# Flamingo block on one core: which transfers the prologue carries, and which store each buffer waits for

**Profiler page.** One profiled execution on the slowest core, in us unless ns is written; L12 is line 12 of the kernel. 1 busy time (PEld: TensorE's weight loads), 2 busy tenths in 40 slices (PEclk: granted clock), 3 DMA queues, 4 the chain that ended last, 5 costly groups with the idle time before them and its releaser, 6 DMA issues.

```text
span 801.6 us, 12276 instructions
## 1 busy us (share of the span) xinstructions
PE 712.1 (89%) x4492; PEld 317.6 (40%) x4492; DVE 600.7 (75%) x1191; ACT 519.1 (65%) x1033; POOL 108.0 (13%) x114
## 2 busy tenths in 40 slices
PE   7999749999999999999999999999999999856950
PEld 4734313333333443444344444433445422344530
DVE  3268729999999988999898889998878974555420
ACT  3526128788788887777888877778776888530210
POOL 1222330000000100003010000020000301263460
PEclk9979759999999999999999999999999998987985
DMA  5678830100001010101031010003010541494235
GB/s 154 206 138 252 173 137 1 29 2 27 6 25 30 28 28 2 27 2 28 4 108 28 1 29 2 28 2 96 15 28 2 159 158 34 150 294 132 32 33 109
DMA packets 42807, 54.85 MB, mean 68 GB/s; under 512 B 7098, under 2 KB 33739, under 8 KB 42364
## 3 DMA queue, kind: packets, MB, share of 16 engines
q1 hardware_dynamic: 39084, 47.97, 21.4%
q0 software_dynamic: 2576, 5.25, 3.6%
q10 hardware_dynamic: 1088, 0.85, 0.5%
HBM read 35.36 MB, written 18.24 MB: 67 GB/s over the span
## 4 chain that ended last, share of the span: by engine, by line
PE 75%; DMA 6%; DVE 6%; ACT 6%; issue 3%; SPq 2%; POOL 1%; POOLq 0%; ACTq 0%
PE ps_v L1451 25%; PE ps_s L1466 16%; PE ps_a L1358 15%; PE ps_s L1309 4%; PE ps_a L1395 3%; PE ps_a L1390 3%; DVE cmax L1055 3%; DMA out<-x_in,split_own 3%; ACT region L957 2%; PE ps_a L1363 2%; PE ps_s L1332 1%; DMA q_scr<-split_own 1%; PE ps_s L1297 1%; ACT split_own L957 1%; SPq L535 1%
## 5 line engine op out<-in xcount | busy, mean ns | idle before, releaser
L1055 DVE TENSOR_REDUCE cmax<-ps_a 128x1 f32<-128x512 f32 x768 | 483.3, 682 | 82.4 <-PE ps_a L1358 77.8
L957 ACT ACTIVATE region<-ps_s 128x512 f32<-128x512 f32 (+1 forms) x543 | 289.5, 601 | 96.2 <-PE ps_s L1466 71.8
L1466 PE MATMUL ps_s<-rows 50*128 50x512 f32 (+1 forms) x807 | 289.3, 446 | 26.1 <-ACT region L957 14.9
L1358 PE MATMUL ps_a<-rows 48*128 48x512 f32 x768 | 273.6, 450 | 4.1 <-DVE cmax L1055 3.2
L1466 PEld LDWEIGHTS ps_s<-rows 50*128 50x128 f32 (+1 forms) x807 | 128.7, 183 | 138.5 <-ACT region L957 86.9
L1358 PEld LDWEIGHTS ps_a<-rows 48*128 48x128 f32 x768 | 124.5, 188 | 133.5 <-DVE cmax L1055 110.8
L957 ACT ACTIVATE split_own<-ps_s 128x512 f32<-128x512 f32 (+1 forms) x264 | 142.3, 600 | 36.1 <-PE ps_s L1466 34.8
L1451 PE MATMUL ps_v<-region 128*17 128x512 f32 (+1 forms) x1112 | 148.9, 608 | 2.1 <-ACT region L957 1.3
L1451 PE MATMUL ps_v<-split_own,region 128*17 128x512 f32 (+1 forms) x552 | 72.6, 598 | 0.8 <-ACT split_own L957 0.8
L762 POOL TENSOR_TENSOR xn_t<-split_own,att_raw 128x512 f32<-128x512 f32 (+1 forms) x8 | 10.1, 1281 | 264.6 <-DMA split_own<-inv_scr 264.6
L767 POOL TENSOR_SCALAR std<-moments 128x4 f32<-128x4 f32 x3 | 0.7, 233 | 275.4 <-DVE moments L1007 275.4
(11 more groups left out here) (164 smaller groups left out, 500.5 us busy)
## 6 DMA issues: line engine op xcount, KB each, us to landing
region<-in_ew SPq DMA_DIRECT2D x10, 1024.0 KB, 11.1
rows<-q_scr SPq DMA_DIRECT2D x32, 128.0 KB, 2.8
rows<-k_scr SPq DMA_DIRECT2D x6, 400.5 KB, 11.0
rows<-q_scr SPq DMA_DIRECT2D x32, 64.0 KB, 2.9
odd_sum<-zeros SPq DMA_DIRECT2D x1, 2048.0 KB, 13.2
out<-x SPq DMA_DIRECT2D x4, 512.0 KB, 6.1
out<-odd_sum POOLq DMA_DIRECT2D x1, 2048.0 KB, 13.1
att_raw<-pv_raw SPq DMA_DIRECT2D x60, 32.0 KB, 2.0
```

The lines of the kernel that those rows point to most:

```text
L957: act.activation(probs(s, kt)[0:keys, h, :], score_bank(s, j)[0:keys, :], ACT.Exp, scale=SCALE).then_inc(exp_done, 1)
L1055: dve.reduce_max(into[:, h % 2, h // 2, t, c:c + 1], bank, AX.X).then_inc(a_free, 1)
L1358: last = pe.matmul(bank, scores_of(q_rows[s.g][rows, h // 2, t * 128:(t + 1) * 128]), scores_of(k_rows[s.g][rows, h // 2, c * 512:(c + 1) ...
L1466: pe.matmul(score_bank(s, j)[0:keys, :], scores_of(k_rows[s.g][rows, h // 2, kt * 128:kt * 128 + keys]), scores_of(q_rows[s.g][rows, h // ...
```

**Old kernel.**

| | value |
|---|---|
| Median of three runs | 804.82 us |
| The profiled execution's own time, and its span | 804.09 us, 801.6 us |
| TensorE matmul busy | 712.1 us (89%) |
| VectorE busy | 600.7 us (75%) |
| ScalarE busy | 519.1 us (65%) |
| GpSimd busy | 108.0 us (13%) |
| Chain that ended last, by engine | PE 75%, DMA 6%, DVE 6%, ACT 6%, issue 3%, SPq 2% |
| Chain, by line, the DMA in it | out<-x_in,split_own 3%; q_scr<-split_own 1% |

**Task.**

```python
# x: 2048 x 256; ctx: 1601 keys x 192; 16 heads of 16
q = layernorm(x) @ Wq + bq;  k = ctx @ Wk + bk;  v = ctx @ Wv + bv
attn = softmax(q k^T * 0.25)                      # per head, 2048 x 1601
h = relu((attn v) @ W1 + b1);  x = x + tanh(g_xattn) * (h @ W2 + b2)
t = layernorm(x)
logits = t @ Wg + bg                              # 16 experts
p = softmax(logits over the 2048 tokens)          # per expert
vals, idx = top_k(p, 64)                          # 64 tokens per expert
y = three layers of 256 x 256 with relu, relu, none, per expert, times vals
x = x + tanh(g_ffn) * scatter_add(y at idx)
```

**Modification.** SyncE's prologue no longer issues the loads of the MLP weights (9 transfers), the zeros of `odd_sum` (2048 KB) and the relays of the keys of groups 2 and 3. These go to steps 2, 3 and 0. The stores of projections 12 and 13 come before `put_neg`. ScalarE no longer waits for the last six stores and the MLP weights in front of step 0, but for each buffer's stores in front of the first write into that buffer. TensorE and ScalarE wait for the weights at the first MLP product, and VectorE's scaling of the bias moves into step 3 (GpSimd adds that bias to `x_in` behind it). VectorE takes the statistics of the last block of x one tile at a time, between row maxima.

```diff
@@ -71,12 +71,14 @@
         + [("k", 1, c, n) for c, n in CHUNKS[1:]] + [("q", 1, 0, QB)] + [("q", m, b * QB, QB) for b in range(1, NB) for m in (0, 1)])
 NPROJ = len(PROJ)
 ON_GPSIMD = [4] + list(range(6, NPROJ))
-FIRST_Q, NORMAL_AFTER, LATE_MOMENTS = 5, 7, 6
+FIRST_Q, NORMAL_AFTER = 5, 7
+LATE_MOMENTS = {8 + 2 * t: (NB - 1, t) for t in range(QT)}
 GPSIMD_ORDER = [("inverse", 0), ("split", 4), ("inverse", 1), ("inverse", 2), ("split", 6), ("inverse", 3)] + [
     ("split", c) for c in range(7, NPROJ)]
 ON_VECTOR = [c for c in range(NPROJ) if c not in ON_GPSIMD]
 SPLIT_BUFS = 6
 SPREAD = 0.85
+SPLITS_IN = {"probs0": [12], "probs1": [13], "probs2": [14, 15], "pv_raw": [10, 11]}
 
 
 MLP_UNITS, LN_UNITS = ["w1_0", "w1_1", "w1_2", "w1_3", "w2_0", "w2_1"], ["tr0", "tr1", "lg"]
@@ -640,19 +642,18 @@
             store(4)
             relay_k(1)
             load_q(Step(1))
-            load_mlp()
-            sp.wait_ge(zeros_ready, 1)
-            sp.dma_start(odd_sum.rearrange("(p t) d -> p t d", p=128),
-                         zeros[:, :].rearrange("p (o d) -> p o d", o=1).broadcast_to([128, T // 128, D])
-                         ).then_inc(odd_zero, 16)
-            for c in range(6, 12):
+            for c in range(6, NPROJ - 2):
                 store(c)
-                if c == 9:
-                    relay_k(2)
-                    relay_k(3)
             put_neg(Step(0))
-            for c in range(12, NPROJ):
+            for c in range(NPROJ - 2, NPROJ):
                 store(c)
+
+            def zero_odd():
+
+                sp.wait_ge(zeros_ready, 1)
+                sp.dma_start(odd_sum.rearrange("(p t) d -> p t d", p=128),
+                             zeros[:, :].rearrange("p (o d) -> p o d", o=1).broadcast_to([128, T // 128, D])
+                             ).then_inc(odd_zero, 16)
 
             def load_experts(groups, upto):
 
@@ -671,6 +672,8 @@
                     spread_inverses(s)
                 if s.n0 == STEPS - 2:
                     load_experts(0, 2)
+                if s.n0 == 0:
+                    relay_k(2)
                 if s.n0 == 1:
                     for c in range(9, NPROJ):
                         sp.wait_ge(stored[c], 32)
@@ -678,6 +681,12 @@
                 if s.n0 + 2 < STEPS:
                     wait(sp, scores_ready, s.count(TILES, -TILES))
                     load_q(s.after(2))
+                if s.n0 == 0:
+                    relay_k(3)
+                if s.n0 == 2:
+                    load_mlp()
+                if s.n0 == 3:
+                    zero_odd()
                 if s.n0 >= NG and s.g == 0:
                     spread_inverses(prev)
                 if s.n0 >= 2 * NG and s.g == 0:
@@ -894,11 +903,6 @@
                         x_normal(i + 1)
                 else:
                     values(i)
-            for c in range(NPROJ - SPLIT_BUFS, NPROJ):
-                act.wait_ge(stored[c], 32)
-
-            act.wait_ge(mlp_in, 16 * LATE_LOADS)
-
             def unit(s, name):
 
                 if name == "neg":
@@ -907,6 +911,8 @@
                 ps_m = bank(s, name)
                 if name.startswith("w1_"):
                     m = int(name[3])
+                    if m == 0:
+                        act.wait_ge(mlp_in, 16 * LATE_LOADS)
                     wait(act, spare_filled, b.use(name) + 1)
                     cols = slice(0, QB) if s.n0 == STEPS else slice(int(name[4]) * QB // 2, (int(name[4]) + 1) * QB // 2)
                     act.activation(hidden[:, m, cols], ps_m[:, 0:cols.stop - cols.start], ACT.Relu,
@@ -935,6 +941,9 @@
             def pv_copy(s):
 
                 wait(act, pv_done, s.count(KT, KT))
+                if s.n0 == 0:
+                    for c in SPLITS_IN["pv_raw"]:
+                        act.wait_ge(stored[c], 32)
                 if s.n0 >= 2:
                     wait(act, att_moved[s.g % 2], s.halves(ATT_DMAS))
                     wait(act, den_moved[s.g % 2], s.halves(16))
@@ -954,6 +963,9 @@
                         wait(act, scores_ready, s.count(TILES, j + 1))
                         if h == 0 and s.n0 * KT + kt >= 3:
                             wait(act, pv_done, s.count(KT, kt - 2))
+                        if h == 0 and s.n0 == 0 and kt < len(prob_slots):
+                            for c in SPLITS_IN[f"probs{kt}"]:
+                                act.wait_ge(stored[c], 32)
                         act.activation(probs(s, kt)[0:keys, h, :], score_bank(s, j)[0:keys, :], ACT.Exp,
                                        scale=SCALE).then_inc(exp_done, 1)
                     if kt == 0 and s.n0 >= 1:
@@ -1025,6 +1037,14 @@
             def x_moments(b):
                 dve.wait_ge(x_loaded[b], 16)
                 moments_of(x_in[:, b * QT:(b + 1) * QT, :], QT * b, QT * b)
+
+            def x_moments_of(b, t):
+                if t == 0:
+                    dve.wait_ge(x_loaded[b], 16)
+                tile = b * QT + t
+                dve.bn_stats(stats[:, tile, :], x_in[:, tile, :]).then_inc(ln_stat, 1)
+                if t == QT - 1:
+                    aggregate(QT * b, QT * b)
 
             def x_normal(b):
                 dve.wait_ge(ln_mean, QT * (b + 1))
@@ -1146,6 +1166,11 @@
             def between(s, kt):
 
                 prev = Step(s.n0 - NG, s.r)
+                if s.n0 == 3 and kt == 0:
+                    dve.wait_ge(mlp_in, 16 * LATE_LOADS)
+                    dve.wait_ge(gates_ready, 1)
+                    dve.tensor_scalar(b2_sb[:, :], b2_sb[:, :], gate[:, 0:1], None, ALU.mult).then_inc(b2_scaled, 1)
+                    dve.tensor_copy(last_id, off[:, 3:3 + QT])
                 if s.n0 >= NG and s.g == 0 and kt == 2:
                     denominators(prev)
                 if s.n0 >= NG:
@@ -1168,16 +1193,12 @@
                             neg_to_parts(s.after(1), i - 2)
 
             for at, (_, i) in enumerate(u for u in PROLOGUE if u[0] == "max"):
-                if at == LATE_MOMENTS:
-                    x_moments(NB - 1)
+                if at in LATE_MOMENTS:
+                    x_moments_of(*LATE_MOMENTS[at])
                 row_max(i)
                 if i == ACH + 3:
                     for j in range(2):
                         neg_to_parts(Step(0), j)
-            dve.wait_ge(mlp_in, 16 * LATE_LOADS)
-            dve.wait_ge(gates_ready, 1)
-            dve.tensor_scalar(b2_sb[:, :], b2_sb[:, :], gate[:, 0:1], None, ALU.mult).then_inc(b2_scaled, 1)
-            dve.tensor_copy(last_id, off[:, 3:3 + QT])
             run_steps(dve, step)
 
             def top_rounds(values, places, src, done):
@@ -1385,6 +1406,7 @@
                 if name.startswith("w1_"):
                     m, n = int(name[3]), int(name[4])
                     if m == 0 and n == 0:
+                        pe.wait_ge(mlp_in, 16 * LATE_LOADS)
                         pe.wait_ge(att_scaled, b.block(1, 2))
                     for k in range(2):
                         last = pe.matmul(ps_m[:, 0:QB // 2], w1_sb[:, k, m * 128:(m + 1) * 128],
@@ -1529,7 +1551,6 @@
                         transpose_neg(Step(0))
             pe.wait_ge(proj_free, NPROJ + KT)
             pe.wait_ge(ones_in, 32 * NG)
-            pe.wait_ge(mlp_in, 16 * LATE_LOADS)
             run_steps(pe, step)
 
             last, past = Step(STEPS - 1), Step(STEPS)
```

**Forecast.** Bound: the hole between prologue and step 0, with maxima's rows and last stores queued behind other transfers. Gains 16.7 + 1 (clock) + 1 (statistics) - 0.5 (GpSimd), about 18 us, gave 786.6 us, between 780 and 794.

**Effect.** The edit saved 2.7% of the run time.

The changed kernel took 779.12 us (median of four runs, 778.02 to 784.49); the kernel before took 803.48 us in the four runs counted with them. The ratio is 0.9728, with a 95% interval of 0.9691 to 0.9765: faster. On 804.82 us the ratio is 21.9 us (804.82 x 0.0272); the forecast of 786.6 us was a ratio of 0.9774, just outside the interval, and the median of 779.12 lies just under the range's low end of 780 (the ratio puts it at 782.9). The profiled execution took 779.39 us with a span of 777.6 us.

What follows compares the result with a forecast made beforehand.

Steps and rivals of the forecast that it cites:

- hole between prologue and step 0: Between TensorE's last row-maximum chunks (95.3 us) and the first exponential (112.96): start moves to about 96.3, gaining 16.7 us.
- Statistics one tile at a time: Taking the statistics one tile at a time gives up to 1 us.
- A shorter hole gives about 1 us: TensorE ran the 12 us after the hole at clock 0.78 against 1.00 afterwards; a shorter hole gains about 1 us there.
- Little or no stall: Third key tile, some 5 us after step 0 starts: stores of projections 14 and 15 land near 101 us, leaving little stall.
- ScalarE's waits by buffer: First exponentials wait for the store of one buffer only; counted within the 16.7 us of the hole.
- 0.5 us lost to GpSimd's additions beside VectorE: GpSimd's additions running beside VectorE were taken off the gain as 0.5 us.
- the danger named for the other side: Step 0: key relays land after row-maximum chunks need them, giving back all 17 us and more, about 812 us; slower 0.02.

**Why the prediction was right in its main step and too small in its sum.**

**The main cause.** The kernel became faster mainly because SyncE's queue in the prologue was relieved of the MLP weights, 2 MB of zeros and the relays of later keys. With the other two parts of the change in place (statistics one tile at a time, ScalarE waiting buffer by buffer) and the transfers left in the prologue in their old order, the first exponential of step 0 starts at 105.85 us and the kernel takes 796.79 us, 0.9939 of the kernel before; with them moved it starts at 90.87 us and the kernel takes 779.12 us, 0.9728. Of these 15.0 us only 5.7 are the hole between prologue and step 0. The other 9.3 are gained inside the prologue: the store that frees a buffer no longer stands behind weights and zeros, so ScalarE does not wait 5.1 us for it and TensorE does not fall to clock 0.50 there (weights and zeros put back alone make the prologue end at 100.13 us in place of 90.76). The forecast did not have this wait. The kernel before did not show it, as its low clock from 50 to 60 us made ScalarE reach that buffer only at 75.40 us, when it was free. Everything behind that point keeps its pace: 21.97 us are won at the end of step 0, and 21.95 us where the last block's rows are stored.

**The hole between prologue and step 0: right.** The forecast was that the time in which TensorE lay nearly idle, from its last row-maximum chunk at 95.3 us to the first exponential at 112.96, would shrink to about 1 us, a gain of 16.7 us. It went from 17.6 us to 0.1 us. The reason given, that the rows of negated maxima and the last stores stood behind queued transfers, held too: with the relays alone put back, TensorE again waited 8.35 us for those rows. The Trainium skill, "DMA: Bandwidth & Descriptors", section "Two DMAs through the same engine are not ordered", says that descriptors in one queue of one DMA engine start in order; the trace agrees, as the last 4 KB transfer of maxima lands 8.0 us after its issue with relays and stores ahead of it.

**Statistics one tile at a time, "up to 1 us": the step that failed, by its size.** The forecast otherwise left the end of the prologue at 95.3 us; it came at 90.76, 4.6 us earlier. In the changed kernel the statistics are worth 5.5 us at the first exponential (96.38 against 90.87 us with the statistics put back in one piece). I saw the 1.4 us of VectorE and missed what followed in the kernel before: TensorE waited 1.23 us behind it, its granted clock then fell from 1.00 to 0.50 of 2.4 GHz for about ten microseconds, and a pair of projection matmuls took 1.70 us in place of 0.94. The Trainium skill, "TensorE: Matmul & The Clock Gate", Part 1, says that "the default state is throttled, and activity releases the throttle". The trace agrees in part: in the kernel before the clock is 0.50 from 100 to 110 us, where TensorE is busy 1.61 of 10 us, and 1.00 in the dense work from 125 to 165 us, but from 52 to 60 us it stays at 0.50 with TensorE shown busy 8.00 of 8.00 us. The gain is not the part's own, though. The same edit on the kernel before gives 802.29 us, a ratio of 1.0017 (0.9994 to 1.0039): there ScalarE then waits 6.02 us for a key store to free its buffer, as the store stands behind the zeros, the prologue ends at 99.62 us in place of 95.32, and the last store sets the start anyway.

**"A shorter hole gives about 1 us" through the clock in the next 12 us: wrong.** The granted clock is 0.53 between 90 and 96 us of the changed kernel, and over the 12 us from the first exponential it averages 0.80, against 0.78 before. The nine last chunks of the prologue come at VectorE's pace with small gaps (TensorE is busy 0.79 to 0.90 of each microsecond from 86 to 89 us), the clock falls there, and step 0 starts at the low level as before. The third key tile starts 6.5 us after the first exponential, against 118.77 - 112.96 = 5.8 us before.

**"Little or no stall" at the third tile: right.** ScalarE is shown waiting 2.46 us there for the last store. But with all stores waited for beforehand that tile still starts 6.0 us behind the first exponential, so the store costs 0.5 us; TensorE at the low clock sets the rest.

**ScalarE's waits by buffer.** The forecast counted them with the hole. Taken away from the changed kernel they cost 6.0 us at the first exponential (786.97 us in all); added to the kernel before with the statistics tile by tile they gain 7.8 us (113.65 to 105.85).

**0.5 us lost to GpSimd's additions beside VectorE: not there.** Step 3, which now has them, takes 229.81 - 195.91 = 33.90 us, and 251.79 - 217.90 = 33.89 us before. The relays and weights in steps 0 and 2 cost as little: no wait for keys of group 2 or 3 shows, so the danger named for the other side did not come.

**The sum.** 17.5 us (hole) + 4.6 us (earlier end of the prologue) = 22.1 us at the first exponential, forecast 18.2. The terms that missed are 4.6 us where 1 stood, nothing where 1 us of clock and a loss of 0.5 us stood, and 17.5 where 16.7 stood. By the ratio the gain is 21.9 us; the profiled pair shows 24.0, of which 2 us lie in the untouched last 80 us and are not explained.

**What to carry to other kernels.**

Order a busy DMA queue by when each landing is needed, and look for landings that are needed early without looking so: a store that frees a buffer, or a few kilobytes that gate the next stage. Judge the parts of such a change against each other, not one by one: one part here was worth 5.5 us on top of the rest and nothing alone, so a fix that shows no gain may be waiting for another. Undone one at a time, the weights with the zeros, the relays, the waits and the statistics cost 9.4, 10.3, 6.0 and 5.5 us at the first exponential, 31.2 in all, where the whole change gains 22.1; such prices do not add up. And a TensorE that is busy 4.00 of 4.00 us can be at half speed; read the granted clock and the length of equal matmuls beside the busy time.

**What the runs showed of the hardware that was not expected.**

- A single wait of 1.23 us of TensorE, in a stretch in which it was otherwise busy (3.92 of 4.00 us just before), stands ahead of a fall of the granted clock from 1.00 to 0.50, which lasted about 10 us though TensorE was shown busy throughout. The pair of wait (1.23 and 1.21 us) and fall appeared in the profiles of both kernels with the statistics in one piece (the one before, and the changed one with that part undone), and in none of the six with them tile by tile.
- In the three kernels where ScalarE waited 5.1 to 6.6 us for a buffer around 70 to 76 us, the clock stayed at 0.50 to 0.52 from 80 to 100 us although TensorE was shown busy over 9 of every 10 us; with the weights and zeros put back it was still 0.50 from 100 to 110 us and came back in step 0 (0.94 from 110 to 120 us).
- Issuing the same transfer can take SyncE longer in a full prologue: the first load of the router's bias took 3.28 us to issue there before the change, 3.61 us with the weights and zeros put back, and 0.47 us in step 2 of the changed kernel. Not each issue is held up: in the kernel before, five of the six loads just ahead of it took 0.42 to 0.47 us each. That the queue's filling is the reason is not shown.
